# Gate folded into the output matrix, and three normalisations moved from VectorE to ScalarE, in a two-layer gated attention kernel

**Trace summary.** How to read it: one execution, slowest core, us unless ns; L and a number is a source line. 1 busy time by engine, 2 the same in 40 slices (tenths; PEclk the granted TensorE clock), 3 DMA queues, 4 the chain that set the end, 5 groups by cost and what they waited for, 6 DMA issues and landing times.

```text
span 767.5 us, 20602 instructions; the slowest of 8 cores (727.6 to 767.5 us)
## 1 busy us (share of the span) xinstructions
PE 640.6 (83%) x6344; PEld 556.6 (73%) x6344; DVE 562.8 (73%) x2056; ACT 439.5 (57%) x1129; POOL 412.1 (54%) x666
## 2 busy tenths in 40 slices
PE   4999999999985169999996788999898999945757
PEld 3888877777774059999996577777777777633747
DVE  2789788888873456666664678888888888469993
ACT  2888787777761024444442477767777777212333
POOL 5343766676664655555552756777777653400703
PEclk9999999999995569999999799999999999956575
DMA  3222222310100012223233222222111100000000
GB/s 86 54 62 62 64 75 56 86 26 16 21 16 5 16 43 70 71 72 72 67 71 45 53 55 56 73 65 60 29 28 28 30 23 6 1 0 1 0 1 15
DMA packets 38397, 32.31 MB, mean 42 GB/s; under 512 B 8992, under 2 KB 32291, under 8 KB 38291
## 3 DMA queue, kind: packets, MB, share of 16 engines
q1 hardware_dynamic: 30928, 21.33, 10.3%
q0 software_dynamic: 6368, 8.89, 5.8%
q10 hardware_dynamic: 995, 0.77, 0.4%
HBM read 23.79 MB, written 7.18 MB: 40 GB/s over the span
## 4 chain that ended last, share of the span: by engine, by line
PE 51%; DVE 28%; issue 11%; another core or an unknown queue 4%; ACT 3%; POOL 1%; DMA 1%; DVEq 0%; SPq 0%; ACTq 0%; POOLq 0%
PE B L1151 8%; PE S L1140 8%; PE S L953 6%; DVE E L1387 5%; DVE mx L1376 4%; PE B L992 4%; PE B L1008 4%; PE PT L970 3%; PE B L933 2%; PE B L1000 2%; DVE xn L1318 2%; DVE On L1411 2%; PE B L934 2%; DVE i L1833 1%
## 5 line engine op out<-in xcount | busy, mean ns | idle before, releaser
L953 PE MATMUL S<-Kbd,G 128*128 128x308 f32 x512 | 163.1, 442 | 2.2 <-ACT G L742 1.9
L742 ACT ACTIVATE G<-B,bq 32x128 f32<-32x128 f32 x256 | 91.9, 359 | 53.3 <-PE B L943 44.2
L1387 DVE TENSOR_TENSOR E<-S,mx 128x512 f32<-128x512 f32 (+1 forms) x256 | 108.3, 464 | 0.2
L617 POOL DMA_INDIRECT Xg<-x_rows,order x71 | 72.1, 1016 | 66.8 <-PE PT L1129 56.9
L1376 DVE TENSOR_REDUCE mx<-S 128x8 f32<-128x616 f32 x128 | 99.8, 780 | 9.7 <-PE S L953 7.0
L953 PEld LDWEIGHTS S<-Kbd,G 128*128 128x128 f32 x512 | 89.1, 194 | 23.5 <-issue 4.3
L772 ACT ACTIVATE PTs<-PT 128x512 f32<-128x512 f32 (+1 forms) x192 | 95.0, 522 | 19.0 <-PE PT L970 9.0
L750 ACT ACTIVATE E<-E 128x616 f32<-128x616 f32 x128 | 91.8, 717 | 7.6 <-DVE E L1387 2.8
L992 PE MATMUL B<-Vbd,PTs 128*64 128x18 f32 x2048 | 81.9, 211 | 5.5 <-issue 3.1
L576 POOL TENSOR_TENSOR Kbd<-XK,hmask 128x308 f32<-128x308 f32 x64 | 45.1, 704 | 73.1 <-ACT XK L723 72.7
L992 PEld LDWEIGHTS B<-Vbd,PTs 128*64 128x64 f32 x2048 | 73.1, 139 | 14.9 <-issue 8.5
(11 more groups left out here) (230 smaller groups left out, 1299.2 us busy)
## 6 DMA issues: line engine op xcount, KB each, us to landing
y_rows<-ysb SPq DMA_DIRECT2D x71, 64.0 KB
w<-in_w SPq DMA_DIRECT2D x16, 256.0 KB, 3.5
ctxT<-in_ctxT SPq DMA_DIRECT2D x64, 58.0 KB
X<-in_x SPq DMA_DIRECT2D x8, 256.0 KB, 3.9
x_rows<-shared SPq DMA_DIRECT2D x32, 64.0 KB, 4.0
Xg<-x_rows,order POOLq DMA_INDIRECT x71
id_rows<-ids,row_u POOLq DMA_INDIRECT x64
YG<-y_rows,slot_i POOLq DMA_INDIRECT x64
```

Of the source, the lines that this page charges most:

```text
L617: nc.gpsimd.indirect_dma_start(out=Xg[b % NX][:], out_offset=None, in_=x_rows, in_offset=bass.IndirectOffsetOnAxis(ap=order[:, b:b + 1], a ...
L742: cp = nc.scalar.activation(QZ[tile.par][rows, q, :], B6[rows, 0:P], ACT.Identity, bias=bq[l][rows, 0:1])
L953: mm = nc.tensor.matmul(SB[b][:, q % 2, 0:QH * LK], QZ[tile.par][:, q, :], Kbd[tile.par][:].rearrange("p h k -> p (h k)"), start=True, sto ...
L1387: sub = nc.vector.tensor_tensor(e, sc[:, :, :, k0:k1], mq[:, :, :, None].to_broadcast([P, 2, QH, k1 - k0]), ALU.subtract)
```

**Starting point.**

| | value |
|---|---|
| time, median of 3 runs (range) | 772.32 us (769.07 to 777.6) |
| the profiled execution's own time | 769.35 us |
| its span on the slowest core, core 1 | 767.5 us |
| spans of all cores | cores 0 to 3 755.6 to 767.5, cores 4 to 7 727.6 to 729.9 us |
| busy over the span | TensorE 640.6, weight loads 556.6, VectorE 562.8, ScalarE 439.5, GpSimd 412.1 us |
| chain that ended last, by engine | PE 51%, DVE 28%, issue 11%, another core or an unknown queue 4%, ACT 3%, POOL 1% |
| `xn` (line 1318) in that chain | 2% of the span |
| mean granted TensorE clock, core 1 | 0.913 of 2.4 GHz |

**Task.**

```python
# x: 4096 tokens x 128, ctx: 77 rows x 64 for each 128 tokens
x = x + tanh(g_xattn[0]) * xattn0(layernorm(x), ctx)   # 16 heads of 8, biases, output matrix Wo and bias bo
x = x + tanh(g_ffn[0])   * moe(layernorm(x))           # 8 experts, the best 2 per token, 128 -> 512 -> 128
x = x + tanh(g_xattn[1]) * xattn1(layernorm(x), ctx)   # 16 heads of 8, no biases
x = x + tanh(g_ffn[1])   * product_key(layernorm(x))   # batch-normalised queries, top 8 of 1024, 8 heads

def layernorm(x):
    return (x - mean(x)) / sqrt(var(x) + 1e-5)          # over the 128 features of a token

def xattn(xn, ctx):
    return softmax(q(xn) @ k(ctx).T / sqrt(8)) @ v(ctx) @ Wo
```

**Patch.**

- `ln_apply`, which writes the normalised tile `xn`, is an ACTIVATE of ScalarE at the end of its step in both layers, in place of a TENSOR_SCALAR of VectorE at the end of its step. It computes `rstd * x + mean_off`.
- `normalise`, which writes `xp` in the second layer, is an ACTIVATE of ScalarE ahead of `q_evac` in place of a TENSOR_SCALAR of VectorE ahead of the second `combine`.
- GpSimd makes `mean_off = -mean * rstd`, one more small operation behind each `rstd` and `rstdp`.
- ScalarE multiplies each layer's output matrix `wo` by tanh of its gate once; the residual is a plain addition of PSUM to X.
- The router's normalisation in the first layer stays on VectorE.

```diff
@@ -533,9 +533,13 @@
                 g = tile + l * TILES
                 pool.wait_ge(s["mv_ready"], g.t + 1)
-                nc.gpsimd.tensor_tensor(veps[tile.par][:], mv[tile.par][:, 1:2], lneps[:, 0:1], ALU.add).then_inc(s["veps_ready"], 1)
-                pool.wait_ge(s["veps_ready"], g.t + 1)
-                nc.gpsimd.tensor_tensor(rstd[tile.par][:], veps[tile.par][:], mhalf[:, 0:1], ALU.pow).then_inc(s["rstd_ready"], 1)
+                nc.gpsimd.tensor_tensor(veps[tile.par][:], mv[tile.par][:, 1:2], lneps[:, 0:1], ALU.add).then_inc(s["rstd_parts"], 1)
+                pool.wait_ge(s["rstd_parts"], 2 * g.t + 1)
+                later(pool, s["xn_ready"], g.t - 1)
+                nc.gpsimd.tensor_tensor(rstd[tile.par][:], veps[tile.par][:], mhalf[:, 0:1], ALU.pow).then_inc(s["rstd_parts"], 1)
+                pool.wait_ge(s["rstd_parts"], 2 * g.t + 2)
+                nc.gpsimd.tensor_scalar(mean_off[tile.par][:], mv[tile.par][:, 0:1], rstd[tile.par][:], -1.0, ALU.mult, ALU.mult)\
+                    .then_inc(s["rstd_ready"], 1)
             def add_output_bias(t):
@@ -550,9 +554,12 @@
             def late_rstd(t):
                 pool.wait_ge(s["mvp_ready"], t + 1)
-                nc.gpsimd.tensor_tensor(vepsp[:, t:t + 1], mvp[:, t, 1:2], lneps[:, 0:1], ALU.add).then_inc(s["vepsp_ready"], 1)
-                pool.wait_ge(s["vepsp_ready"], t + 1)
-                nc.gpsimd.tensor_tensor(rstdp[:, t:t + 1], vepsp[:, t:t + 1], mhalf[:, 0:1], ALU.pow).then_inc(s["rstdp_ready"], 1)
+                nc.gpsimd.tensor_tensor(vepsp[:, t:t + 1], mvp[:, t, 1:2], lneps[:, 0:1], ALU.add).then_inc(s["rstdp_parts"], 1)
+                pool.wait_ge(s["rstdp_parts"], 2 * t + 1)
+                nc.gpsimd.tensor_tensor(rstdp[:, t:t + 1], vepsp[:, t:t + 1], mhalf[:, 0:1], ALU.pow).then_inc(s["rstdp_parts"], 1)
+                pool.wait_ge(s["rstdp_parts"], 2 * t + 2)
+                nc.gpsimd.tensor_scalar(mean_offp[:, t:t + 1], mvp[:, t, 0:1], rstdp[:, t:t + 1], -1.0, ALU.mult, ALU.mult)\
+                    .then_inc(s["rstdp_ready"], 1)
             def centre(t):
@@ -722,6 +729,22 @@
                     later(act, s["kbd_ready"], g.t - 1)
                     nc.scalar.activation(XK[tile.par][:], B6[:, 0:P + LK], ACT.Copy).then_inc(s["xk_evac"], 1)
+                def ln_apply(tile, l=l):
+
+                    g = tile + l * TILES
+                    act.wait_ge(s["rstd_ready"], g.t + 1)
+                    later(act, s["pre_done"], g.t - 1)
+                    nc.scalar.activation(xn[tile.par][:], X[:, tile.t, :], ACT.Identity, bias=mean_off[tile.par][:],
+                                         scale=rstd[tile.par][:]).then_inc(s["xn_ready"], 1)
+
+                def normalise(t):
+
+                    act.wait_ge(s["rstdp_ready"], t + 1)
+                    if t >= OWN + 2:
+                        act.wait_ge(s["xc_ready"], t - 1)
+                    nc.scalar.activation(own_row(t)[:], X[:, t, :], ACT.Identity, bias=mean_offp[:, t:t + 1],
+                                         scale=rstdp[:, t:t + 1]).then_inc(s["xp_ready"], 1)
+
                 def v_evac(tile, l=l):
                     g = tile + l * TILES
@@ -773,21 +796,31 @@
                                          PTB[b][0:rows, 0:blocks * P].rearrange("p (h n) -> p h n", h=blocks),
                                          ACT.Copy).then_inc(s["pt_evac"], 1)
+                ln_apply(Tile(0, 0))
+                ln_apply(Tile(0, 1))
                 xk_evac(Tile(0, 0))
                 q_evac(Tile(0, 0), 0)
                 q_evac(Tile(0, 0), 1)
                 xk_evac(Tile(0, 1))
+                ln_apply(Tile(1, 0))
                 v_evac(Tile(0, 0))
                 for b in range(NS):
                     q_evac(Tile(0, 1), b)
                     exps(Tile(0, 0), b)
+                def scale_output(layer):
+
+                    nc.scalar.activation(wo[layer][:], wo[layer][:], ACT.Identity, scale=tg[:, layer:layer + 1])\
+                        .then_inc(s["tanh_set"], 1)
+
                 def step(tile):
                     if tile.t < 4:
                         if tile.t == 0 and l == 0:
                             act.wait_ge(s["small_loaded"], 16 * N_SMALL)
                             nc.scalar.activation(tg[:], gates[:], ACT.Tanh).then_inc(s["tanh_set"], 1)
+                            act.wait_ge(s["tanh_set"], 1)
+                            scale_output(0)
                         for dst, src in moe_loads[2 * tile.t:2 * tile.t + 2] if l == 0 else ():
                             act.dma_start(dst, src).then_inc(s["moe_loaded"], 16)
                     pt_evac(tile, 0)
@@ -799,6 +832,8 @@
                         v_evac(tile + 1)
                     pt_evac(tile, 1)
                     pt_evac(tile, 2)
+                    if l == 1 and tile.t >= 2:
+                        normalise(tile.t - 2)
                     if has(tile + 2):
                         q_evac(tile + 2, 0)
                     if has(tile + 1):
@@ -809,8 +844,13 @@
                         xrt_evac(tile.t - 2)
                     if has(tile + 1):
                         exps(tile + 1, 1)
+                    if has(tile + 3):
+                        ln_apply(tile + 3)
                 attn_tiles(step)
                 ot_evac(Tile(TILES // 2 - 1, 1))
+                if l == 1:
+                    normalise(TILES - 2)
+                    normalise(TILES - 1)
                 if l == 0:
                     def x_evac(b):
@@ -842,6 +882,8 @@
                             x_evac(b + 2)
                         if b + 1 < BLOCKS:
                             relu_low(b + 1)
+                    act.wait_ge(s["moe_loaded"], 16 * N_MOE)
+                    scale_output(1)
             def sim_evac(i):
@@ -1003,8 +1045,8 @@
                     g = tile + l * TILES
                     pe.wait_ge(s["ot_evac"], g.t + 1)
-                    if l == 0 and first(tile):
-                        pe.wait_ge(s["small_loaded"], 16 * N_SMALL)
+                    if first(tile):
+                        pe.wait_ge(s["tanh_set"], 2 + l)
                     nc.tensor.matmul(WO, OTs[:], wo[l][:], start=True, stop=True).then_inc(s["wo_done"], 1)
                 pre(Tile(0, 0))
@@ -1310,26 +1352,10 @@
                 wait_apart(dve, s["consts_set"], s["stats_ready"], g.t + 1)
                 nc.vector.bn_aggr(mv[tile.par][:], st6[tile.par][:]).then_inc(s["mv_ready"], 1)
-            def ln_apply(tile, l):
-
-                g = tile + l * TILES
-                dve.wait_ge(s["rstd_ready"], g.t + 1)
-                later(dve, s["pre_done"], g.t - 1)
-                nc.vector.tensor_scalar(xn[tile.par][:], X[:, tile.t, :], mv[tile.par][:, 0:1], rstd[tile.par][:],
-                                        ALU.subtract, ALU.mult).then_inc(s["xn_ready"], 1)
-
             def late_mv(t):
                 wait_apart(dve, s["consts_set"], s["statsp_ready"], t + 1)
                 nc.vector.bn_aggr(mvp[:, t, :], st6p[:, t, :]).then_inc(s["mvp_ready"], 1)
-
-            def normalise(t):
-
-                dve.wait_ge(s["rstdp_ready"], t + 1)
-                if t >= OWN + 2:
-                    dve.wait_ge(s["xc_ready"], t - 1)
-                nc.vector.tensor_scalar(own_row(t)[:], X[:, t, :], mvp[:, t, 0:1], rstdp[:, t:t + 1],
-                                        ALU.subtract, ALU.mult).then_inc(s["xp_ready"], 1)
             def own_evac(t):
@@ -1417,8 +1443,7 @@
                     dve.wait_ge(s["wo_done"], g.t + 1)
                     if l == 0:
                         dve.wait_ge(s["bo_added"], tile.t + 1)
-                    nc.vector.scalar_tensor_tensor(out=X[:, tile.t, :], in0=WO, scalar=tg[:, l:l + 1], in1=X[:, tile.t, :],
-                                                   op0=ALU.mult, op1=ALU.add).then_inc(s["x_updated"], 1)
+                    nc.vector.tensor_tensor(X[:, tile.t, :], WO, X[:, tile.t, :], ALU.add).then_inc(s["x_updated"], 1)
                 def later_stats(tile):
@@ -1432,7 +1457,6 @@
                         combine(t, 1)
                     ln_stats(tile, l)
                     ln_mv(tile, l)
-                    ln_apply(tile, l)
                 v_rest(Tile(0, 0))
                 for b in range(NS):
                     maximum(Tile(0, 0), b)
@@ -1457,8 +1481,6 @@
                         route_apply(at - 2)
                     for c in ranked_last:
                         slot_sum(c)
-                    if l == 1 and at >= 2:
-                        normalise(at - 2)
                     if l == 1 and has(tile + 3):
                         combine(at + 3, 1)
                     if has(tile + 3):
@@ -1519,8 +1541,6 @@
                     chosen_now = groups_at(at, CHOOSE_LAG) if l == 0 else []
                     for c in chosen_now:
                         choice_numbers(c)
-                    if has(tile + 3):
-                        ln_apply(tile + 3, l)
                     for c in chosen_now:
```

(9 more changed lines are left out.)

**Forecast.** TensorE was taken as nearest to the limit in both attention stages, its second-stage idle time almost all a wait for VectorE's `On`. The sum was 772.3 - 9.6 - 2.6 + 2 = 762 us, range 748 to 775 us.

**Effect.** Change in run time: +0.67%.

The kernel is slower. The median of 20 runs of the changed kernel is 774.98 us, beside 769.49 us for 20 runs of the kernel before on the same chip; the ratio is 1.0067, with a 95% interval of 1.0042 to 1.0091. That is about 5 us more, where 10 us less had been forecast. The profiled execution took 773.18 us, with a span of 771.3 us on its slowest core, core 3. (Both kernels also have runs in which one die is slowed; the ratios leave them out.)

The account below looks back on a forecast made before the run.

Parts of the forecast that it names:

- I count 0.3 us for each of 32 steps: Second attention stage: moving `xn` and `xp` off VectorE shortens its wait ahead of `rden`, 9.6 us in all.
- Second-layer steps: Second attention stage: VectorE's relief brings back 0.3 us in each of 32 steps, 9.6 us.
- the other case: Second layer, ahead of `rden`: if the unnamed releaser came no earlier, taking `xn` away would only lengthen VectorE's wait.
- Its ceiling: Second layer: the gain could be at most TensorE's idle wait for `On`, 0.9 us a step, 25.9 us in 28 steps.
- First-layer steps: First attention stage: with TensorE 20 us idle, a gain of 0.08 us a step, 2.6 us.
- The starts: Start and end of the attention stages: the longer way through GpSimd costs about 1 us.
- The prices: Added operations: two on ScalarE at about 0.28 us each, two small ones on GpSimd at about 0.19 us.
- The rival, ScalarE's order, 786 us: Both layers: in-order ScalarE delays `pt_evac` and `q_evac`, 9 plus 4.5 us; chance of slower by over 1%, 0.12.

**Why the prediction was wrong.**

The prediction was 762 us, from 772.3 us less 9.6 us in the second layer, less 2.6 us in the first, plus 2 us for a longer way at the starts. It fell in the step "I count 0.3 us for each of 32 steps": it took VectorE's wait ahead of `rden`, the reciprocal of the softmax sums that stands ahead of the outputs' normalisation `On`, for something that VectorE's relief could shorten.

**The main cause.** In the second layer a small GpSimd operation was put into a loop that already closed through GpSimd. `mean_off` runs between `rstd` and the two gathers of each step; on cores 0 to 3, which set the time, TensorE's signals for finished value products are held until 1.6 to 1.8 us (medians) behind the start of the second gather, VectorE waits for them, and the next step's keys wait for VectorE. `mean_off` moved the gathers back by 0.36 us in each step, and the stage grew from 210.7 to 215.6 us in the mean of these cores. That is less than 0.36 us a step, since the last gather to `rden` became shorter by up to 0.1 us (medians) and three steps in the middle of core 1's stage were 0.6 to 2.1 us shorter than before, which wasn't explained; its median step grew from 6.97 to 7.23 us. With `mean_off` left out of the second layer and all else of the change kept, the stage took 210.7 us again and the kernel 770.5 us (ratio to the kernel before 1.0019). With `mean_off` alone added to the kernel before, that kernel went to 781 us (ratio 1.0154); that run shows the cost of the operation and not its path, since the stage there also grew on cores 4 to 7, by 7 us, where no signal is held.

**Second-layer steps, -9.6 us forecast, +4.9 us measured.** VectorE's time was not what the stage lacked. With the gathers replaced by plain loads of other rows and GpSimd kept busy, the kernel before took 743.8 us, with steps of 5.94 us in place of 6.97 and both normalisations on VectorE. The prediction named the other case, that the unnamed releaser comes no earlier and the wait only grows; that is what happened (from 19.5 to 30.4 us on core 1, and to 30.0 us with `mean_off` left out, where the stage was as long as before), and it had given it too little weight. It read the wait's label as unknown and still put a gain on it, while the trace's update records named the releaser. Its ceiling was read too high as well: the 25.9 us were the wait of TensorE's weight loads, while the matmuls waited 19.4 us for `On` and stood idle 20.5 us in that window. And its 0.69 us for VectorE's `xn` was that of one step; the median of the second layer is 0.39 us.

**First-layer steps, -2.6 us forecast, -6.1 us measured, on cores 0 to 3.** The size was wrong and the reason too. Part of the 6.1 us is how executions differ: two further kernels with this layer as before took 214.0 and 215.0 us beside 216.7, and the other variants of the changed kernel 210.4 to 211.4 us beside 210.6. On cores 4 to 7, where no signal is held in this stage, it grew from 197.9 to 200.3 us. On cores 0 to 3 the signal of the output product (`wo_done`) came late by 0.82 to 1.07 us in the median before and by 0.22 to 0.57 us after, so the gain goes with signals that are held less, beside GpSimd's indirect stores of ids. That was read from the traces and not tested by a run.

**The starts, +1 us forecast for the longer way through GpSimd, +1.0 us measured at the first `On` and +3.2 us at the second layer's first keys.** The term was mis-sized, since it counted GpSimd's time and not ScalarE's order. ScalarE was made to write the second tile's `xn` ahead of copying the first tile's keys, and that `xn` waits for GpSimd behind two gathers. Moving it behind those copies brought the first keys from 12.5 to 10.3 us behind the last expert output.

**The prices.** ScalarE's `xn` was priced at 0.28 us from a copy out of PSUM; it took 0.478 us out of SBUF, and `xp` 0.49 us. GpSimd's operation was priced at 0.19 us and took 0.26 us, 0.36 us with its wait. Most of ScalarE's gap of 0.2 us goes with the scale and bias, which `xn` reads from a column of SBUF each and the priced copy doesn't have. Among ScalarE's operations on 128x128 elements in the same trace, a copy out of PSUM took 0.277 us and one with a bias column (`HT`) 0.363; out of SBUF, an exponential without columns took 0.309 us, `wo` with one column 0.402 and `xn` with two 0.478. The functions differ too, so a column's 0.08 to 0.09 us is an estimate from these rows. The Trainium skill (VectorE: DVE Perf Modes, The TRN2 errata) gives ScalarE 224 cycles plus the elements for SBUF to SBUF and 172 plus the elements from PSUM, an estimate of 0.04 us between the two sources at its 1.2 GHz. The trace has 0.03 us between them where neither has a column (0.309 and 0.277).

**The rival, ScalarE's order, 786 us.** It exists and was hidden. With the gathers replaced in both kernels the changed one took 751.0 us against 743.8, with steps of 6.21 for 5.94 us. In the real kernel the held signals cover it on cores 0 to 3: without `mean_off` the stage took the same 210.7 us as before. On cores 4 to 7, where none is held, the changed kernel's step is 6.21 us as well. Moving `xn` ahead of an exponential on ScalarE left the step at 6.21 us. That it is the added time in that queue, and not the place of one operation, is argued from there and not shown.

**What stays open.** 2.4 us are in the part behind the second attention, where cores of one execution differ by 6 us; two further kernels with this part as before took 113.1 and 112.9 us there, as much as the changed one (112.6). The kernel before with `mean_off` added lost 12 us, of which its stage shows 6. Why the signals are held beside the gathers wasn't found.

**What to carry to other kernels.**

A wait whose releaser the profile doesn't name must be traced to its semaphore before a gain is put on it: here `rden` waited for TensorE's late signal, and work taken off VectorE only lengthened the wait. Before an operation is added to a helper engine, see whether that engine's next instruction is on the loop of the step: 0.36 us of GpSimd ahead of a gather cost 5 us in 32 steps, while 0.8 us a step taken off VectorE (the second layer's medians of `xn`, 0.394, and `xp`, 0.382) gave nothing. When in-order work moves to another engine, its place at the start of a stage wants its own look, because everything behind it waits for its input.

**What the runs showed of the hardware.**

TensorE's semaphore updates can come long after the work. Beside GpSimd's indirect gathers those of the value products were late by 1.38 to 1.55 us in the median on cores 0 to 3 and by 0.02 us on cores 4 to 7, and then came 0.06 us apart; the updates of VectorE, ScalarE and GpSimd that can be matched in 25 of the same steps of core 1 before came 0.008 to 0.011 us behind the end of their work in the median. With plain loads by SyncE and filler on GpSimd TensorE's were 0.02 us late on all cores, and the kernel was 3% faster. Part of that gain has another cause, since the stage also fell from 195.6 to 189.5 us on cores 4 to 7. What in a gather holds the signals back wasn't found.

The dies differ by this and by little else in the second attention: before, its mean was 210.7 us on cores 0 to 3 and 195.6 us on cores 4 to 7; with plain loads it was 189.5 us on all of them.

A busy TensorE in the profile is not one at its limit: in the same 140 us window of core 2, with the gathers replaced, it was busy for 140.00 us in both kernels, with 1643 matmuls recorded in one and 1549 in the other.
